# Three projection tiles of the next batch, moved up among the channel end and the token steps

## The chip, the cores and the metric

The kernel runs on one core of one Trainium2 chip. The metric is device time in microseconds (us). The engines are TensorE (PE in the rows, PEld for its weight loads), VectorE (DVE), ScalarE (ACT), GpSimd (POOL) and SyncE, whose queue of DMA issues is SPq. Each engine works through its own queue in the order in which the kernel wrote it, and waits at semaphores.

## The reference

Two cross-attention layers follow each other on x (4 batches, 1024 tokens, 320 features) with a short context. Layer 0 has 20 heads over 64 context rows. Layer 1 has 8 heads over 60 of those rows, and adds a second path: the last 4 context rows make channel queries that attend over all tokens of x, and the tokens' own small softmax spreads the result back.

```
# layer 0
q, k, v = x @ Wq, ctx @ Wk, ctx @ Wv
x = softmax(q k^T / sqrt(16)) v @ Wo + bo + x
# layer 1
hs = mha(x @ Wq, enc @ Wk, enc @ Wv)                    # 8 heads, 40 wide
ca_q1 = einsum('btc,th->bch', ca, Wq_ca)[:, indices, :]  # channel queries
ca_hs1 = mha(ca_q1, x, x)                               # channel attention over the tokens of x
ca_hs2 = mha(ca_hs1 @ Wq, ca @ Wk_ca, ca @ Wv_ca)       # 4 keys
x = (hs + ca_hs2) @ Wout + b_out + x
```

## The kernel before, in words

A batch is worked in two halves of 512 tokens. Features lie on the partitions in three tiles (128, 128, 64). A float32 product is made of several float32r products, each operand split into a high and a low part: a projection tile is eight matmuls of 128x512.

The order of all work is written out by hand as lists of steps: START (opening: context, first half of batch 0), STEADY (a loop that runs three times) and LAST (the second half of the last batch). A step is a name with its arguments. Each engine has a function for each name it takes part in, and `run` calls them in the order of the list; so a step's place in the list is its place in the queue of every engine at once. In STEADY the second entry of a step says whether it belongs to the batch at hand (0) or to the next (1). One turn finishes layer 1 and the channel path of a batch while it works layer 0 of the next batch and the first half of that batch's layer 1.

Results go through PSUM banks in two rings: layer 0 uses banks 0 to 2, layer 1 and the channel path banks 4 to 6; banks 3 and 7 hold sums. A `Ring` gives each named tile a position; position modulo three is its bank, and two semaphores per bank count how often it was filled and read. `wait_free` lets TensorE write a tile when the one before it in its bank was read, `wait_full` lets a reader start. In the kernel before, the second ring numbers the tiles of the next batch first, which is the true order as long as every such tile comes after all tiles of the batch at hand.

The steps that the change touches, in one turn:

- `channel_end` (the last products of the channel attention), `maxima0` 3 and `shift0` (row maxima of layer 0 for the softmax shift, TensorE with VectorE, then DMAs by SyncE).
- The token steps: `tokens` (TensorE transposes CO_sb, VectorE normalises into hs), `tokens_back` (transposes back, ScalarE copies), `token_scores` (TensorE, then VectorE takes the maximum m and difference d), `token_softmax` (ScalarE exponential e, VectorE s, r, p and the split P), `spread` (TensorE, ScalarE casts P3S), `final` (TensorE; VectorE adds into x1T; SyncE stores x1T to out_T, lines 555 and 556).
- `attend0` parts 0 to 3: the ten score tiles of layer 0 and their exponentials on ScalarE (line 713); part 4 takes the sums over them on TensorE (line 1246).
- `project1`: the three projection tiles q of layer 1. TensorE does eight matmuls a tile from X1H and X1L, ScalarE casts to q1H (line 754), VectorE subtracts to q1L (line 1007) and frees the bank; SyncE then sends part of q1 to GS (line 545).
- `handover`: ScalarE copies X into x1T (line 747) for the next batch. It waits until the stores of the same half of x1T have landed:

```python
R0.wait_read(act, b, "wo", s, 2)
act.wait_ge(out_done[s], b * 32 + 1)
nc.scalar.copy(x1T[:, :, half(s)], X[:, :, half(s)]).then_inc(x1_here, 1)
```

- `naturals`: TensorE transposes x1T (line 1293), after the handover; ScalarE copies.
- `load1` and `blocks1`: the packed keys of the next batch for layer 1, and GpSimd's block tables of them.

Of the kernel before, what the change touches and what calls it, by code (L numbers as in the profile page):

```python
# [69 lines left out]
class Ring:  # L70
# [42 lines left out]

    def wait_before(self, eng, b, s, *name):

        if s:
            self.wait_read(eng, b, *name)
        else:
            eng.wait_ge(self.free[(len(self.names) - 1) % len(self.banks)], b * self.per + 1)
# [52 lines left out]
def names_of(steps):  # L172

    for name in ring1_order(steps):
        if name[0] == "fin":
            yield from ((*name, t) for t in range(3))
        else:
            yield name


START = [("clear",), ("load_first", 0), ("keys", 0), ("store_keys",), ("load_first", 1), ("split_query",), ("split0", 0, 0), ("load0", 0),
# [12 lines left out]
         ("maxima0", 0, 1, 3), ("naturals", 0, 0, 0), ("naturals", 0, 0, 1), ("naturals", 0, 0, 2),  # L194
# [27 lines left out]
          ("channel_values", 0, 11), ("maxima0", 1, 1, 2), ("channel_end", 0), ("maxima0", 1, 1, 3), ("shift0", 1, 1),  # L222
          ("tokens", 0), ("tokens_back", 0),
          ("token_scores", 0), ("token_softmax", 0), ("attend0", 1, 1, 0),
          ("spread", 0), ("final", 0, 0), ("attend0", 1, 1, 1), ("final", 0, 1), ("project1", 1, 0, 0),
# [36 lines left out]
def layers(nc, a, scr, out):  # L262

    with ExitStack() as ctx:
# [11 lines left out]
        R1.last = {n: i for i, n in enumerate(names_of(FIRST_HALF + LAST))}  # L276
        assert set(R1.last) == set(R1.turn)
# [184 lines left out]
        def _(sp):  # L462
# [67 lines left out]
            def load1(b):  # L530

                R1.wait_before(sp, b, 0)
                sp.dma_start(KT1[:], keys_of(b, 1)).then_inc(pack1_here, 16)
                sp.dma_start(TOK[:], scratch("TOK", b)).then_inc(pack1_here, 16)
                sp.dma_start(V1[:], scratch("V1", b)).then_inc(pack1_here, 16)
                sp.dma_start(A3[:], scratch("A3", b)).then_inc(pack1_here, 16)
                sp.dma_start(VW[:].bitcast(F32), scratch("VW", b)).then_inc(pack1_here, 16)
# [111 lines left out]
        def _(act):  # L649
# [99 lines left out]
            def project1(b, s, t):  # L749

                if t == 0:
                    R1.wait_before(act, b, s, "wo", 0, 2)
                R1.wait_full(act, b, "q", s, t)
                nc.scalar.copy(q1H[:, t], R1.bank("q", s, t)[:]).then_inc(q1_hi, 1)  # L754
# [81 lines left out]
        def _(dve):  # L836
# [173 lines left out]
            def maxima1(b, s, qt):  # L1010
                if qt == 0:

                    R1.wait_before(dve, b, s, "maxT", 0)
# [79 lines left out]
            run(dve, {"clear": clear, "keys": keys, "split_query": split_query, "values0_of": values0_of,  # L1093
# [10 lines left out]
        def _(pe):  # L1104
# [162 lines left out]

            def normalize0(b, s):
# [167 lines left out]
            run(pe, {"keys": keys, "split_query": split_query, "values0_of": values0_of, "context_keys": context_keys,  # L1436
# [159 lines left out]
```

## Time and profile before

| | |
|---|---|
| median of 3 runs | 724.0 us (721.18 to 724.91) |
| the profiled execution | 722.94 us, its span 721.2 us |
| TensorE busy | 628.0 us, 87% of the span |
| VectorE, ScalarE, GpSimd busy | 365.9, 292.7, 92.3 us |
| mean granted TensorE clock | 0.942 |

The span runs from the first to the last instruction of the profiled execution; start times in the rows count from its start. A granted clock of 1.00 is 2.4 GHz, of 0.50 it is 1.2 GHz. An idle time in square brackets is the time that the engine stood just before the row, with the instruction that ended it.

### The profile page before, as it was taken

The page shows a single profiled execution, that of the slowest core. Times are in us where ns is not written, and L with a number is a line of the kernel's source. Part 1 is how long each engine was busy: PE and PEld are TensorE (multiplying, and loading weights), DVE is VectorE, ACT ScalarE, POOL GpSimd, SP SyncE. Part 2 cuts the span into 40 slices and gives each one's busy share as a digit, 9 for nine tenths or more (in the row PEclk, how much of TensorE's full clock was granted, in tenths as well). Part 3 has the DMA queues.
Part 4 walks back from the last instruction along what each step waited for, and adds up shares of the span by engine and source line. Part 5 has one row for each costly group of instructions (what it writes and reads, how often), then busy time and mean ns, then how long its engine had stood idle before and what let it go on. Part 6 is the DMA issues. An engine that isn't in the chain of part 4 may idle for free.

```text
span 721.2 us, 10646 instructions
## 1 busy us (share of the span) xinstructions
PE 628.0 (87%) x3670; PEld 417.5 (58%) x3670; DVE 365.9 (51%) x658; ACT 292.7 (41%) x586; POOL 92.3 (13%) x78
## 2 busy tenths in 40 slices
PE   3887894998999988899999988899999988899795
PEld 2755472676556656576556656576546656565462
DVE  5543480464763444454763354455772445366503
ACT  1321542543425544352434635352445535433171
POOL 5330410005020003004020003013020003000000
PEclk9969896999989989999999989999999979999996
DMA  8944433014300324114200324014200332000002
GB/s 254 241 121 150 123 108 78 2 29 110 76 1 2 76 55 132 40 30 117 69 1 1 82 69 133 18 32 123 60 1 1 99 103 56 1 12 1 0 1 73
DMA packets 35276, 48.38 MB, mean 67 GB/s; under 512 B 13139, under 2 KB 17667, under 8 KB 35232
## 3 DMA queue, kind: packets, MB, share of 16 engines
q1 hardware_dynamic: 33984, 43.03, 22.2%
q0 software_dynamic: 1248, 4.72, 2.2%
q8 instruction: 33, 0.54, 0.3%
q14 instruction: 11, 0.09, 0.0%
HBM read 17.85 MB, written 9.60 MB: 38 GB/s over the span
## 4 chain that ended last, share of the span: by engine, by line
PE 61%; DVE 13%; SPq 6%; DMA 6%; issue 6%; ACT 6%; DVEq 0%; ACTq 0%
PE bank L1166 44%; PE bank L1378 6%; SPq L504 4%; DVE cmax L1047 4%; PE bank L1246 3%; DMA loaded_EX<-in_EX 2%; DVE nmax L943 2%; DMA QS<-nmaxT 2%; PE bank L1237 1%; ACT recH L721 1%; DMA scratch_KT<-early_kT0L 1%; DVE nmax L1015 1%; PE bank L1293 1%; PE bank L1209 1%; PE bank L1422 1%
## 5 line engine op out<-in xcount | busy, mean ns | idle before, releaser
L802 ACT ACTIVATE PO<-bank 128x384 f32<-128x384 f32 x128 | 54.0, 500 | 35.1 <-PE bank L1166 34.8
L713 ACT ACTIVATE loaded_P<-bank 128x512 f32<-128x512 f32 x80 | 43.4, 597 | 60.7 <-PE bank L1166 60.3
L1047 DVE TENSOR_REDUCE cmax<-bank 128x1 f32<-128x512 f32 x96 | 59.7, 679 | 7.4 <-PE bank L1166 7.2
L943 DVE TENSOR_REDUCE nmax<-bank 128x8 f32<-128x512 f32 x64 | 40.7, 683 | 28.7 <-PE bank L1166 28.6
L639 POOL TENSOR_TENSOR XL<-X_sb,XH 128x1024 fp32r<-128x1024 f32 x8 | 18.8, 2351 | 260.2 <-ACT XH L685 260.2
L1378 PE MATMUL bank<-PO,X1N_sb 128*64 128x192 f32 x512 | 52.0, 335 | 0.0
L1166 PE MATMUL bank<-GS_sb,CAS_sb 96*128 96x512 f32 x96 | 42.5, 476 | 7.3 <-DVE cmax L1047 4.0
L1166 PE MATMUL bank<-QS,KS_sb 116*128 116x512 f32 x80 | 33.6, 496 | 17.0 <-issue 8.3
L1378 PEld LDWEIGHTS bank<-PO,X1N_sb 128*64 128x64 f32 x512 | 32.6, 136 | 14.3 <-issue 9.4
L995 DVE SCALAR_TENSOR_TENSOR X_sb<-bank,bo_sb,X_sb 128x512 f32<-128x512 f32 x24 | 18.0, 750 | 42.4 <-PE bank L1166 42.3
L1166 PE MATMUL bank<-CAS_sb,GS_sb 97*128 97x384 f32 x128 | 36.6, 375 | 2.2 <-ACT PO L802 1.8
L721 ACT ACTIVATE recH<-rec,group_rows 128x128 fp32r<-128x128 f32 x64 | 20.4, 392 | 39.8 <-DVE rec L1021 39.8
L1166 PE MATMUL bank<-PO,V_sb 128*128 128x512 f32 x80 | 36.4, 601 | 0.0
L1007 DVE TENSOR_TENSOR q1L<-bank,q1H 128x512 fp32r<-128x512 f32 x24 | 16.6, 692 | 37.9 <-ACT q1H L754 37.9
L1166 PEld LDWEIGHTS bank<-GS_sb,CAS_sb 96*128 96x128 f32 x96 | 18.3, 193 | 30.2 <-DVE cmax L1047 12.2
L692 ACT CAST q0H<-bank 128x512 fp32r<-128x512 f32 x24 | 14.1, 586 | 52.6 <-PE bank L1166 52.6
L1166 PEld LDWEIGHTS bank<-QS,KS_sb 116*128 116x128 f32 x80 | 16.6, 217 | 28.1 <-issue 12.6
L1166 PE MATMUL bank<-XH,Wq0H 128*128 128x512 f32 x72 | 26.7, 426 | 6.8 <-DVE Wq0L L874 6.8
L773 ACT ACTIVATE PO<-bank 128x512 f32<-128x512 f32 x32 | 19.2, 599 | 32.6 <-PE bank L1166 32.6
L593 POOL TENSOR_TENSOR KB1H_sb<-KT,mKB_sb 128x256 fp32r<-128x256 f32 (+1 forms) x12 | 6.5, 544 | 198.9 <-DMA VW_sb<-scratch_VW 189.4
L1166 PEld LDWEIGHTS bank<-CAS_sb,GS_sb 97*128 97x128 f32 x128 | 22.1, 188 | 15.6 <-ACT PO L802 7.7
L754 ACT CAST q1H<-bank 128x512 fp32r<-128x512 f32 x24 | 14.2, 591 | 40.3 <-PE bank L1166 40.3
(172 smaller groups left out, 1306.3 us busy)
## 6 DMA issues: line engine op xcount, KB each, us to landing
QS<-q0H SPq DMA_DIRECT2D x176, 64.0 KB, 2.0
X_sb<-in_xT POOLq DMA_DIRECT2D x6, 768.0 KB, 6.5
QS<-q0L SPq DMA_DIRECT2D x64, 64.0 KB, 2.0
out_T<-x1T SPq DMA_DIRECT2D x8, 512.0 KB, 2.9
X_sb<-in_xT SPq DMA_DIRECT2D x2, 768.0 KB, 9.2
QS<-nmaxT SPq DMA_DIRECT2D x8, 160.0 KB
scratch_V<-early_V SPq DMA_DIRECT2D x1, 1280.0 KB, 7.4
V_sb<-scratch_V SPq DMA_DIRECT2D x4, 320.0 KB, 3.2
```

The lines of the kernel that those rows point to most:

```text
L504: sp.dma_start(QS0[seg, p].bitcast(F32), x.bitcast(F32)).then_inc(stack_here, 16)
L639: nc.gpsimd.tensor_tensor(XL[:], X[:, 0:2, half(s)], XH[:, 0:2].bitcast(F32), ALU.subtract)\
L713: R0.read(nc.scalar.activation(P0[:, i], R0.bank("sT", s, i)[:], ACT.Exp, scale=SCALE0), "sT", s, i)
L721: nc.scalar.activation(recH[:, c], rec[:], ACT.Copy, scale=group_rows[:, c:c + 1]).then_inc(rec_hi, 1)
L773: R1.read(nc.scalar.activation(P1[:, p], R1.bank("sT", s, p)[:], ACT.Exp, scale=SCALE1), "sT", s, p)
L802: R1.read(nc.scalar.activation(PCA[:, n % CSLOTS], R1.bank("csT", p, kt)[:, 0:PC], ACT.Exp, scale=SCALE1), "csT", p, kt)
L943: R0.read(nc.vector.tensor_reduce(nmax0[:, qt, 8 * t:8 * t + 8], R0.bank("max", s, qt, t)[:].rearrange("p (h k) -> p h k", k=NK), axis=AX. ...
L995: R0.read(nc.vector.scalar_tensor_tensor(x, R0.bank("wo", s, t)[:], bo0[:, t:t + 1], x, ALU.add, ALU.add), "wo", s, t)
L1047: R1.read(nc.vector.tensor_reduce(cmax2[:, m, s:s + 1], R1.bank("cmax", m, s)[:], axis=AX.X, op=ALU.max), "cmax", m, s)
L1166: last = nc.tensor.matmul(ring.bank(*name)[0:rows, 0:cols], lhsT, rhs, start=(i == 0), stop=(i == len(parts) - 1))
L1246: last = nc.tensor.matmul(sums0[32 * c:32 * c + 32, 0:P], OH0[:, p], P0[:, p, P * c:P * c + P], start=(p == 0), stop=(p == PAIRS0 - 1))
L1378: last = nc.tensor.matmul(sums1[64 * i:64 * i + 64, 0:C], X1N[:, kt, head:head + 64], PCA[:, n % CSLOTS, C * i:C * i + C], start=(kt == 0) ...
```

## The change

In STEADY the three `project1` steps of the next batch's first half leave their places behind the finals and go ahead: the first right behind `channel_end`, the second behind the last `maxima0`, the third between `tokens` and `tokens_back`. The parts of `attend0` move by one step: part 0 now stands ahead of `token_softmax`, part 1 ahead of `spread`, part 2 between the two finals. `handover` and `load1` follow the second final.

Since tiles of the next batch now come ahead of tiles of the batch at hand, the second ring numbers its tiles in the order of a turn, from the first tile of the next batch on. The first batch has no batch ahead of it, so eleven tiles and two more that would have been there are stood in for in START by `absent`: a wait and a semaphore increment on TensorE and on VectorE each, no work.

```diff
+    def absent(self, *name):
+        k = self.at[name] % len(self.banks)
+        return self.full[k], self.free[k]
...
+PASSED = [("cnT", 0), ("cnT", 1), ("cs3",), ("cexp", 0), ("cexp", 1), *(("fin", s, t) for s in range(2) for t in range(3))]
...
-          ("channel_values", 0, 11), ("maxima0", 1, 1, 2), ("channel_end", 0), ("maxima0", 1, 1, 3), ("shift0", 1, 1),
+          ("channel_values", 0, 11), ("maxima0", 1, 1, 2), ("channel_end", 0), ("project1", 1, 0, 0), ("maxima0", 1, 1, 3),
...
-        R1.last = {n: i for i, n in enumerate(names_of(FIRST_HALF + LAST))}
+        order = [(n, ahead) for name, ahead, *which in STEADY for n in names_of([(name, *which)])]
+        first = [ahead for _, ahead in order].index(1)
+        R1.turn = R1.at = {n: i - first if ahead else len(order) - first + i for i, (n, ahead) in enumerate(order)}
+        R1.last = R1.turn | {n: len(order) - first + i for i, n in enumerate(names_of(LAST))}
...
             def load1(b):
-                R1.wait_before(sp, b, 0)
+                R1.wait_last(sp, b, "fin", 1, 2)
...
             def project1(b, s, t):
                 if t == 0:
-                    R1.wait_before(act, b, s, "wo", 0, 2)
+                    if s:
+                        R1.wait_read(act, b, "wo", 0, 2)
+                    else:
+                        R1.wait_last(act, b, "wo", 1, 2)
...
             def scores1(b, s, p):
-                    R1.wait_before(act, b, s, "wo", 0, 2)
+                    if s:
+                        R1.wait_read(act, b, "wo", 0, 2)
+                    else:
+                        R1.wait_last(act, b, "fin", 1, 2)
...
+            def absent(*name):
+                R1.wait_full(dve, -1, *name)
+                dve.sem_inc(R1.absent(*name)[1], 1)
...
+            def absent(*name):
+                R1.wait_free(pe, -1, *name)
+                pe.sem_inc(R1.absent(*name)[0], 1)
```

`maxima1` on VectorE has its gate renamed in the same way, to the last `maxT` tile.

TensorE's queue in a turn, from the last maxima of layer 0 (KB0H_sb) over the shift (nmax0) and the token transposes (CO_sb) to the transposes back (hs); before:

```order
L1166 MATMUL bank1<-KB0H_sb,q0H 128x512
L1166 MATMUL bank2<-KB0H_sb,q0H 128x512
L88 REGISTER_ALU
L1199 MATMUL bank0<-KB0H_sb,q0H 128x256 x2
L105 REGISTER_ALU
L1209 MATMUL bank1<-ident_sb,nmax0 20x128 x4
L1397 REGISTER_ALU
L1401 MATMUL bank6<-ident_sb,CO_sb 97x128 x4
L1401 MATMUL bank4<-ident_sb,CO_sb 97x128 x4
L1411 MATMUL bank5<-ident_sb,hs 128x97 x2
```

The end of the same stretch of TensorE's queue now, from the last maxima's final pair to the transposes back:

```order
L1224 MATMUL bank0<-KB0H_sb,q0H 128x256 x2
L1191 MATMUL bank5<-X1H,W1H 128x512 x2
L1191 MATMUL bank5<-X1H,W1L 128x512 x3
L1191 MATMUL bank5<-X1H,W1H 128x512
L1191 MATMUL bank5<-X1L,W1H 128x512 x2
L105 REGISTER_ALU
L1234 MATMUL bank1<-ident_sb,nmax0 20x128 x4
L1426 REGISTER_ALU
L1430 MATMUL bank6<-ident_sb,CO_sb 97x128 x4
L88 REGISTER_ALU
L1430 MATMUL bank4<-ident_sb,CO_sb 97x128 x4
L88 REGISTER_ALU
```

The eight matmuls on X1H and X1L are the second tile q; the first stands in the same form ahead of the maxima, the third right behind the last row, ahead of the transposes of hs.

ScalarE's queue around the token softmax (e3 is its exponential, loaded_P0 the exponentials of layer 0, P3S the casts after the spread); before:

```order
L820 ACTIVATE e3<-d3 97x64
L713 ACTIVATE loaded_P0<-bank2 128x512
L96 REGISTER_ALU
L713 ACTIVATE loaded_P0<-bank0 128x512
L713 ACTIVATE loaded_P0<-bank1 128x512
L713 ACTIVATE loaded_P0<-bank2 128x512
L96 REGISTER_ALU
L825 CAST P3S<-bank5 96x512
L825 CAST P3S<-bank6 96x512
```

And now:

```order
L725 ACTIVATE loaded_P0<-bank2 128x512
L96 REGISTER_ALU
L725 ACTIVATE loaded_P0<-bank0 128x512
L725 ACTIVATE loaded_P0<-bank1 128x512
L725 ACTIVATE loaded_P0<-bank2 128x512
L105 REGISTER_ALU
L838 ACTIVATE e3<-d3 97x64
L96 REGISTER_ALU
L725 ACTIVATE loaded_P0<-bank0 128x512
L725 ACTIVATE loaded_P0<-bank1 128x512
L843 CAST P3S<-bank6 96x512
L843 CAST P3S<-bank4 96x512
```

Four exponentials of layer 0 went from behind e3 to ahead of it, two more to ahead of the casts.

ScalarE's queue from the casts P3S to the copy x1T (the handover); before:

```order
L825 CAST P3S<-bank6 96x512
L96 REGISTER_ALU
L713 ACTIVATE loaded_P0<-bank0 128x512
L713 ACTIVATE loaded_P0<-bank1 128x512
L119 REGISTER_ALU
L754 CAST q1H<-bank4 128x512
L754 CAST q1H<-bank5 128x512
L713 ACTIVATE loaded_P0<-bank2 128x512
L96 REGISTER_ALU
L713 ACTIVATE loaded_P0<-bank0 128x512
L746 ISA
L747 COPY x1T<-X_sb 128x3x512
```

And now:

```order
L843 CAST P3S<-bank4 96x512
L725 ACTIVATE loaded_P0<-bank2 128x512
L96 REGISTER_ALU
L725 ACTIVATE loaded_P0<-bank0 128x512
L758 ISA
L759 COPY x1T<-X_sb 128x3x512
```

The two casts q1H and two exponentials that stood ahead of the copy are gone from here; two exponentials are left.

## Rows read from the trace of the kernel before

**Rows 1.** The page, part 4: shares of the chain that ended last.
```profile
PE 61%; DVE 13%; SPq 6%; DMA 6%; issue 6%; ACT 6%; DVEq 0%; ACTq 0%
```

**Rows 2.** Instructions in time (start, length, engine, line), first turn, 255 to 263.
```profile
255.90 0.73 PE L1166 MATMUL bank<-KB0H_sb,q0H 128*128 128x512 f32 x2
...
256.43 1.29 DVE L943 TENSOR_REDUCE nmax<-bank 128x8 f32<-128x512 f32 x2 [0.17 <-PE bank L1166]
...
257.64 0.68 DVE L951 TENSOR_REDUCE nmax<-bank 128x8 f32<-128x512 f32 x1
...
258.37 1.05 PE L1209 MATMUL bank<-ident_sb,nmax 128*20 128x128 f32 x8 [1.51 <-DVE nmax L951]
...
260.86 0.47 PE L1411 MATMUL bank<-ident_sb,hs 97*128 97x97 f32 x3 [0.39 <-DVE hs L1064]
...
261.96 1.53 PE L1422 MATMUL bank<-A_sb,PO 128*97 128x32 f32 x12
```

**Rows 3.** The same view, first turn, 264 to 271.
```profile
264.04 0.26 ACT L820 ACTIVATE e<-d 97x64 f32<-97x64 f32 x1 [1.58 <-DVE d L1072]
264.20 2.04 ACT L713 ACTIVATE loaded_P<-bank 128x512 f32<-128x512 f32 x4
...
265.87 0.94 PE L1166 MATMUL bank<-EX_sb,P 97*96 97x512 f32 x2 [0.48 <-DVE P L1084]
...
267.88 1.88 DVE L1091 TENSOR_TENSOR x1T<-bank,x1T 128x512 f32<-128x512 f32 x3 [2.07 <-PE bank L1166]
...
270.58 0.60 SPq L556 DMA_DIRECT2D out_T<-x1T  x1
```

**Rows 4.** The same view, first turn, 273 to 289.
```profile
273.50 0.42 PEld L1166 LDWEIGHTS bank<-X1H,W1H 128*128 128x128 f32 x2
...
273.98 0.59 ACT L754 CAST q1H<-bank 128x512 fp32r<-128x512 f32 x1 [3.73 <-PE bank L1166]
...
274.60 0.69 DVE L1007 TENSOR_TENSOR q1L<-bank,q1H 128x512 fp32r<-128x512 f32 x1 [2.71 <-ACT q1H L754]
...
275.35 0.66 PEld L1166 LDWEIGHTS bank<-QS,KS_sb 116*128 116x128 f32 x3
...
277.23 1.49 ACT L747 COPY x1T<-X_sb 128x1536 f32<-128x1536 f32 x1
...
278.95 1.79 POOL L593 TENSOR_TENSOR KB1H_sb<-KT,mKB_sb 128x256 fp32r<-128x256 f32 x3 [63.73 <-DMA VW_sb<-scratch_VW]
279.10 0.49 PE L1293 MATMUL bank<-ident_sb,x1T 128*128 128x128 f32 x3
...
279.52 2.39 PE L1246 MATMUL bank<-loaded_P,OH_sb 128*32 128x128 f32 x80
...
288.79 1.82 PE L1306 MATMUL bank<-KB1H_sb,q1H 128*128 128x192 f32 x12
```

**Rows 5.** DMA issues of 268 to 277: KB each, median us to landing.
```profile
out_T<-x1T SPq DMA_DIRECT2D x2, 128.0 KB, 2.8
```

**Rows 6.** Stretches: length, busy time of PE, PEld, DVE, ACT, POOL, clock, DMA.
```profile
12.00:18.00 6.00, 0.00 (x0) 0.00 (x0) 4.95 (x4) 1.31 (x1) 4.47 (x3) 1.00 1.05 350
70.00:72.00 2.00, 0.00 (x0) 0.00 (x0) 0.00 (x0) 0.81 (x1) 0.00 (x0) 0.90 0.50 175
...
266.00:268.00 2.00, 1.76 (x4) 0.84 (x5) 0.12 (x1) 1.31 (x3) 0.00 (x0) 0.54 0.00 0
272.00:274.00 2.00, 2.00 (x8) 1.57 (x8) 0.00 (x0) 0.02 (x1) 0.00 (x0) 0.75 0.93 306
```

**Rows 7.** Instructions in time: layer 0's sums in the opening and in turn one.
```profile
72.85 1.14 PE L1246 MATMUL bank<-loaded_P,OH_sb 128*32 128x128 f32 x16 [5.30 <-ACT loaded_P L713]
...
211.31 4.15 PE L1246 MATMUL bank<-loaded_P,OH_sb 128*32 128x128 f32 x80
```

**Rows 8.** The same view, opening: TensorE ahead of layer 0's scores, second half.
```profile
116.61 0.77 PE L1166 MATMUL bank<-QS,KS_sb 116*128 116x512 f32 x1 [8.35 <-issue]
```

More of the change, by code:

```diff
@@ L192 @@
          ("project0", 0, 1, 2), ("handover", 0, 0), ("project1", 0, 0, 0), ("maxima0", 0, 1, 0),
[1 row of a table removed]
-         ("maxima0", 0, 1, 3), ("naturals", 0, 0, 0), ("naturals", 0, 0, 1), ("naturals", 0, 0, 2),
+         ("project1", 0, 0, 1), ("maxima0", 0, 1, 1), ("absent", "cnat", 0), ("absent", "cnat", 1),
+         ("project1", 0, 0, 2), *(("absent", *n) for n in PASSED), ("maxima0", 0, 1, 2), ("maxima0", 0, 1, 3),
+         ("naturals", 0, 0, 0), ("naturals", 0, 0, 1), ("naturals", 0, 0, 2),
          ("naturals", 0, 0, 3), ("shift0", 0, 1), ("maxima1", 0, 0, 0), ("maxima1", 0, 0, 1), ("maxima1", 0, 0, 2),
@@ L221 @@
           ("channel_values", 0, 9), ("maxima0", 1, 1, 1), ("channel_values", 0, 10),
-          ("channel_values", 0, 11), ("maxima0", 1, 1, 2), ("channel_end", 0), ("maxima0", 1, 1, 3), ("shift0", 1, 1),
-          ("tokens", 0), ("tokens_back", 0),
-          ("token_scores", 0), ("token_softmax", 0), ("attend0", 1, 1, 0),
-          ("spread", 0), ("final", 0, 0), ("attend0", 1, 1, 1), ("final", 0, 1), ("project1", 1, 0, 0),
[2 rows of a table removed]
[3 rows of a table added]
+          ("spread", 0), ("final", 0, 0), ("attend0", 1, 1, 2), ("final", 0, 1), ("handover", 1, 0), ("load1", 1),
[2 rows of a table added]
           ("attend0", 1, 1, 5), ("rec_split0", 1, 1), ("attend0", 1, 1, 6), ("normalize0", 1, 1), ("naturals", 1, 0, 1),
@@ L275, in layers @@
                   [sem(f"l1_bank{i}_read") for i in range(3)])
-        R1.last = {n: i for i, n in enumerate(names_of(FIRST_HALF + LAST))}
-        assert set(R1.last) == set(R1.turn)
+        order = [(n, ahead) for name, ahead, *which in STEADY for n in names_of([(name, *which)])]
+        first = [ahead for _, ahead in order].index(1)
+        R1.turn = R1.at = {n: i - first if ahead else len(order) - first + i for i, (n, ahead) in enumerate(order)}
+        R1.last = R1.turn | {n: len(order) - first + i for i, n in enumerate(names_of(LAST))}
+        assert set(R1.last) == set(R1.turn) == set(R1.names)
         sums0, sums1 = bank[3], bank[7]
@@ L1011, in maxima1 @@
                 if qt == 0:
-                    R1.wait_before(dve, b, s, "maxT", 0)
+                    if s:
+                        R1.wait_read(dve, b, "maxT", 0)
+                    else:
+                        R1.wait_last(dve, b, "maxT", 1)
                 R1.wait_full(dve, b, "max", s, qt)
@@ L1091, in final @@
                     R1.read(nc.vector.tensor_tensor(x, R1.bank("fin", s, t)[0:r], x, ALU.add), "fin", s, t)
-            run(dve, {"clear": clear, "keys": keys, "split_query": split_query, "values0_of": values0_of,
+            run(dve, {"absent": absent, "clear": clear, "keys": keys, "split_query": split_query, "values0_of": values0_of,
                       "context_keys": context_keys, "tokens_split": tokens_split, "context_queries": context_queries,
@@ L1434, in final @@
                     products(R1, b, ("fin", s, t), FT[t], [(VW[:, P * t:P * t + FT[t]], P3S[:, s])])
-            run(pe, {"keys": keys, "split_query": split_query, "values0_of": values0_of, "context_keys": context_keys,
+            run(pe, {"absent": absent, "keys": keys, "split_query": split_query, "values0_of": values0_of, "context_keys": context_keys,
                      "context_queries": context_queries, "context_values": context_values,
```

7 rows, old and new, of tables (START, STEADY) are left out of this document.

## The prediction

> **What bounds the kernel now.** I read the page first: the chain that ended last is TensorE's for 61% of the span and VectorE's for 13% [rows 1]. TensorE runs its queue in the written order, so a wait in one place pushes back all that follows. Then I followed the first steady turn in order of time, from the end of the channel work (255.9 us) to the sums of layer 0 (279.5). The other two turns have the same rows, so one stands for three.
>
> The reader is to see four things there. TensorE waits between the last maxima and the shift (1.51 us, VectorE still reduces) and waits a little at each token step [rows 2]. The softmax of the tokens runs through ScalarE and VectorE from 264.04 to the spread at 265.87 [rows 3]. From about 266 to 273 the granted clock is at its lower level, 1.2 GHz [rows 6]. And three projection tiles, the part that the change moves, fill TensorE between the finals and the natural tiles: that stretch is when the output of the first half travels to memory, so ScalarE's copy x1T (the handover) starts at 277.23 with no wait in front of it [rows 4].
>
> **The change, step by step, in one turn.**
>
> 1. First tile. It goes ahead of the last maxima and starts at 255.9 in their place. One tile takes TensorE 1.85 us (weight loads at 273.50 and, for what follows the tile, 275.35) [rows 4]. Cast 0.59 and subtraction 0.69 follow [rows 4], and on VectorE the subtraction is now queued ahead of the three reductions of the last maxima: 255.9 + 1.85 + 0.2 for the last result + 0.59 + 0.69 is 259.25. The reductions took 256.43 to 258.32 [rows 2], 1.89 us, and now end near 261.2. The shift, which waits for them, starts at 261.25 instead of 258.37: 2.9 late.
>
> 2. Second tile, 258.5 to 260.35: inside that longer wait, no cost.
>
> 3. Third tile. Shift and token transposes run 258.37 to 260.47 (0.39 before 260.86) [rows 2], 2.1 us, so the tile starts near 263.35 and ends at 265.2. The transposes back were at 260.86 and are now at 265.2: 4.3 late. The token scores want the bank that this tile holds until its cast and subtraction are done: about 265.4 + 0.59 + 0.69 = 266.7 instead of 261.96, 4.75 late.
>
> 4. The first scores of layer 0 now come ahead of the token softmax on ScalarE. Before, e started 0.55 after the token scores' end (263.49 to 264.04) and the four exponentials behind it [rows 3]. Now the score tiles follow the token scores (266.7 + 1.5), their four exponentials, 2.04 us, begin 0.4 later near 268.6, and e stands behind them: about 270.7 instead of 264.04, 6.7 late.
>
> 5. From e to the end of the first three adds into x1T took 264.04 to 269.76 [rows 3], its tail at half clock. I move that block whole and take off 0.3, half of what the full clock could give on its few matmuls: adds end near 276.2 (275.9 to 276.5). The second output transfer is issued 0.82 after the adds (270.58) [rows 3] and lands 2.8 later [rows 5]: 279.8.
>
> 6. Here a wait appears that the old order hid. The handover needs this landing, because it overwrites x1T; before, the landing (273.4) lay 3.8 us ahead of the copy at 277.23, behind the three tiles. Now nothing is left between the finals and the natural tiles but two score tiles. ScalarE waits until 279.8, copies for 1.49 [rows 4], and the first natural tile starts near 281.3 instead of 279.10: 2.2 late (1.9 to 2.55). Queued behind the copy on ScalarE are the last two exponentials; behind the natural tile on TensorE the sums and everything after.
>
> 7. Clock. TensorE then stands still from about 277 to 281.3. In the opening a wait of 5.30 us ahead of the same sums [rows 7] had the clock fall inside it: no work from 70 to 72, granted clock 0.90 on the mean [rows 6], and the rest ran low. At the lower level the sums take 4.15 us [rows 7] against 2.39 [rows 4], 1.8 more. I take 1.8; the ends are 0 (no fall) and 3.5, what the low stretch of 266 to 273 costs (6.9 us at half rate) [rows 6].
>
> On this point a page speaks against the change. The Trainium skill, TensorE: Matmul & The Clock Gate, section What's actually happening, says that the throttled level is the default and only activity releases it, so a new standstill in each turn would restart low each time. The trace agrees at 70 to 72, but not at 12 to 18, where TensorE did nothing and the recorded clock stayed at 1.00 [rows 6]. By the rule the cost of step 7 is there; by the row of 12 to 18 it would be 0, which is the first rival below.
>
> A page also has a price for the landing. The Trainium skill, DMA: Bandwidth & Descriptors, section Latency and other measured facts, puts the fixed cost of a transfer at about 2 us; with that in place of 2.8 the estimate of the whole would come out 2.4 us lower. The row of this very transfer is used.
>
> Parts at nothing. Moving load1's release and the gates of scores1 and maxima1 to another tile of the ring names the same events. The loads of load1 slip with the finals by some 6 us, so the Pool's key blocks begin near 285 instead of 278.95; the maxima that need the first three of them (1.79 us) come at 288.79 plus the delay [rows 4], so cover of some 4 us stays. The three GS transfers now go out ahead of the outputs on SyncE, behind the third tile at 266.7 and well before the outputs are ready. The thirteen placeholder handshakes run once, in the opening, where TensorE stands 8.35 us ahead of its next scores [rows 8] for SyncE's transfers; with 1.3 us for the third tile's cast and subtraction they would have to take over 0.54 us each to show. Should each take as long as a 0.69 subtraction it costs 1.9 once; I take 0. The last batch keeps its order and only renames banks: 0.
>
> Sum: 2.2 + 1.8 = 4.0 us a turn, three turns 12.0. The profiled execution took 722.9 (span 721.2 and 1.7 around it), 1.1 under the median of the runs, 724.0; so 734.9, said as 735. Its own range is 728.6 (three times 1.9) to 743 (three times 2.55 + 3.5, and 1.9).
>
> **Rivals.**
>
> *The clock stays up in the new standstill.* For it: the idle 12 to 18 at 1.00, and the three tiles keep the stretch before it denser than it was. Against it: the fall in the opening's wait. Then 722.9 + 3 x 2.2 = 729.5.
>
> *Late, but paid back elsewhere.* Low stretches also hit the sums of the other half, as at 211.31 [rows 7]; a shifted phase may move two of the three turns out of that, 1.8 each. From 729.5 that leaves about 726, within 0.5% (which is about what a measurement of this kernel can tell from no change). Against it: nothing in the change aims there, and a shift may as well bring such a stretch.
>
> *The handover does not wait: faster.* Place: ScalarE's copy x1T. If the outputs have landed when the two exponentials before it end, near 275.9, the copy ends at 277.4 and the natural tile starts 1.65 earlier than before; three turns give 5, so 718. It decides at the end of the first adds: they would have to be done by 272.2, 3.7 us before my figure, so both the 2.0 of the exponentials ahead of e and much of the 2.9 at the shift would have to be hidden. For it: TensorE's own work in the stretch is the same and its small waits do get filled. Against it: those delays follow from queue order on VectorE and ScalarE. The line between gain and loss is a copy start at 277.6.
>
> **How the numbers follow.** Forecast 0.50 (0.06 of it above 743), clock stays up 0.27, paid back 0.13, faster 0.10. The predicted time is 735. The range 722 to 743 leaves out the faster case and the top of the forecast, some 0.16; the forecast and the first rival alone span 728.6 to 743. Slower by over 0.5%: 0.50 + 0.27 = 0.77; within 0.5%: 0.13; faster: 0.10.
>
> **What would show it.** In the changed profile: the shift some 2.9 us after where it was, counted from the end of the channel work; e directly behind four exponentials; out_T's second transfer issued near 277 of this turn's time; an idle ScalarE ahead of the copy x1T of about 4 us; TensorE idle ahead of the first natural tile by as much; its start 25.4 us after 255.9 instead of 23.2; the sums at 4.15 or 2.39. The prediction is wrong if the copy follows the exponentials without a wait, if the natural tile comes less than 23.2 after the channel work, or if the time is gained in the opening or the last batch.

## The result, and the profile after

The changed kernel takes 737.8 us (median of 4 runs, 733.9 to 743.8) against 722.6 us (median of 4, 720.4 to 724.9): slower, ratio 1.0192 with a 95% interval of 1.0148 to 1.0235. The forecast was 735. The profiled execution of after took 743.84 us, the slowest of its four (span 741.8), that of before 722.94 (span 721.2). So the two traces differ by 20.6 us where the medians differ by 15.2, and numbers read from the traces are somewhat large. Of all executions in this document one, of 715.8 us in run 11, counts as slow and is left out.

The chain that ended last, by engine (answers [rows 1]): VectorE's share rises from 13% to 16%, DMA's from 6% to 7%.

```profile
PE 57%; DVE 16%; ACT 7%; DMA 7%; SPq 6%; issue 6%; DVEq 0%; ACTq 0%
```

The first steady turn in order of time (start, length, engine, line, tile; idle time before it and what ended it in brackets). The first row is the start of the first projection tile, right behind the channel work; it answers 255.90 of [rows 2], and these two times are called the anchor from here on. The natural tile and the sums answer 279.10 and 279.52 of [rows 4].

```profile
253.83 0.74 PE L1191 MATMUL bank<-X1H,W1H 128*128 128x512 f32 x2
...
259.16 1.05 PE L1234 MATMUL bank<-ident_sb,nmax 128*20 128x128 f32 x8 [0.63 <-DVE nmax L969]
...
264.51 1.55 PE L1451 MATMUL bank<-A_sb,PO 128*97 128x32 f32 x12 [0.90 <-DVE q1L L1029]
...
268.57 0.25 ACT L838 ACTIVATE e<-d 97x64 f32<-97x64 f32 x1
...
270.39 1.17 PE L1191 MATMUL bank<-EX_sb,P 97*96 97x512 f32 x2 [1.43 <-DVE P L1109]
...
272.63 1.88 DVE L1116 TENSOR_TENSOR x1T<-bank,x1T 128x512 f32<-128x512 f32 x3 [2.30 <-PE bank L1191]
...
275.33 0.56 SPq L568 DMA_DIRECT2D out_T<-x1T  x1
...
278.12 1.47 ACT L759 COPY x1T<-X_sb 128x1536 f32<-128x1536 f32 x1 [3.12 <-DMA out_T<-x1T]
...
279.72 0.90 PE L1322 MATMUL bank<-ident_sb,x1T 128*128 128x128 f32 x3 [3.28 <-ACT x1T L759]
280.55 4.17 PE L1271 MATMUL bank<-loaded_P,OH_sb 128*32 128x128 f32 x80
...
284.80 0.96 DVE L980 RECIPROCAL rec<-bank 128x128 f32<-128x128 f32 x1 [8.15 <-PE bank L1271]
...
286.57 4.74 DVE L988 SCALAR_TENSOR_TENSOR recL<-rec,group_rows,recH 128x128 fp32r<-128x128 f32 x4 [0.82 <-ACT recH L733]
...
288.42 2.75 POOL L605 TENSOR_TENSOR CAS_sb<-TOK_sb,mCAS_sb 96x1536 fp32r<-96x1536 f32 x1
...
295.12 1.82 PE L1335 MATMUL bank<-KB1H_sb,q1H 128*128 128x192 f32 x12
```

The copy x1T (the handover) now waits for the landing of the store, with 3.12 us of idle ScalarE in front of it; the first natural tile comes 25.89 us after the anchor (279.72 less 253.83) where it was 23.20 in [rows 2, 4]; the sums take 4.17 instead of 2.39. The wait is there in each of the three turns, which the view of the copy's line shows (idle time before it, times):

```profile
L759 ACT COPY x1T<-X_sb x8: 1472/1473/1480, 93.1 to 655.0; 128x1536 f32<-128x1536 f32 x8
its engine sat idle before it (us, times) until:
  DMA out_T<-x1T: 9.4, 3
```

And the low clock, which before lasted from about 266 to 273 [rows 6], begins at 267.2 of this turn and lasts until 284.2, some 17 us, and so in every turn (stretch, length, busy time of PE, PEld, DVE, ACT, POOL, then granted clock):

```profile
267.00:285.00 18.00, 12.77 (x106) 8.54 (x110) 5.28 (x13) 7.82 (x15) 0.30 (x1) 0.53 0.39 120
437.00:455.00 18.00, 12.71 (x93) 8.26 (x95) 5.30 (x14) 8.29 (x15) 0.00 (x0) 0.53 0.41 124
605.00:623.00 18.00, 12.72 (x107) 8.45 (x110) 5.27 (x13) 7.90 (x15) 0.00 (x0) 0.53 0.38 120
```

Where the 20.6 us of the two traces lie: the opening is 2.1 shorter (anchor 253.83 for 255.90); the three stretches from anchor to reciprocals are 4.9, 4.9 and 4.3 longer, 14.0 in all; from the reciprocals of the first turn to its second handover 3.6 are lost once more; and the first attention of the other half is 1.5 and 3.7 longer in the first two turns, at a low clock. That gives 20.7; the stretches left over are each within 0.7 of before, both ways, and cancel.

### The profile page after: what moved, and what is told of

Read it like the earlier page. It is cut to its first block, busy times and chain, and to the rows that moved or that the text cites. A ratio compares the mean times of both kernels' runs of the same rounds, so it can differ in the third digit from the quotient of the medians.

```text
span 741.8 us, 10677 instructions
## 1 busy us (share of the span) xinstructions
PE 637.3 (86%) x3670; PEld 426.2 (57%) x3670; DVE 368.1 (50%) x658; ACT 293.0 (39%) x586; POOL 93.3 (13%) x78
## 3 DMA queue, kind: packets, MB, share of 16 engines
q1 hardware_dynamic: 33984, 43.03, 21.5%
## 4 chain that ended last, share of the span: by engine, by line
PE 57%; DVE 16%; ACT 7%; DMA 7%; SPq 6%; issue 6%; DVEq 0%; ACTq 0%
PE bank L1191 41%; PE bank L1407 6%; SPq L516 4%; PE bank L1271 4%; DVE cmax L1072 3%; DVE nmax L961 2%; DMA loaded_EX<-in_EX 2%; DMA QS<-nmaxT 2%; DMA loaded_Wq<-in_Wq 1%; PE bank L1262 1%; DVE x1T L1116 1%; PE bank L1322 1%; DMA out_T<-x1T 1%; ACT recH L733 1%; DVE nmax L1040 1%
## 5 line engine op out<-in xcount | busy, mean ns | idle before, releaser
L980 DVE RECIPROCAL rec<-bank 128x128 f32<-128x128 f32 x8 | 7.7, 957 | 58.8 <-PE bank L1271 58.8
L1271 PE MATMUL bank<-loaded_P,OH_sb 128*32 128x128 f32 x640 | 29.5, 363 | 6.8 <-ACT loaded_P L725 6.8
L1191 PE MATMUL bank<-XH,Wq0H 128*128 128x512 f32 x72 | 26.8, 427 | 7.5 <-DVE Wq0L L892 7.5
L1191 PE MATMUL bank<-KB0H_sb,q0H 128*128 128x512 f32 x64 | 26.0, 476 | 6.8 <-DVEq L976 2.8
L1271 PEld LDWEIGHTS bank<-loaded_P,OH_sb 128*32 128x32 f32 x640 | 25.0, 150 | 11.7 <-ACT loaded_P L725 7.3
L791 ACT ACTIVATE PO<-bank 128x512 f32<-128x512 f32 x32 | 19.1, 598 | 31.9 <-PE bank L1191 31.9
```

What stands on the lines that cost most here:

```text
L1191: last = nc.tensor.matmul(ring.bank(*name)[0:rows, 0:cols], lhsT, rhs, start=(i == 0), stop=(i == len(parts) - 1))
L1271: last = nc.tensor.matmul(sums0[32 * c:32 * c + 32, 0:P], OH0[:, p], P0[:, p, P * c:P * c + P], start=(p == 0), stop=(p == PAIRS0 - 1))
```

## The experiments

Twelve kernels ran. Ratios are to the kernel before, in runs of the same chip; 0.001 is 0.7 us. The chip differs between groups of runs, so runs are best compared by their ratios. "CAS away" is the edit of the fifth run. The code shown is abridged.

| run | edit of | median us | ratio, 95% interval |
|---|---|---|---|
| the changed kernel | | 737.8 | 1.0192 (1.0148 to 1.0235) |
| 1 no landing | after | 732.9 | 1.0108 (1.0063 to 1.0154) |
| 2 cover | after | 736.7 | 1.0153 (1.0100 to 1.0205) |
| 3 third tile back | after | 732.6 | 1.0116 (1.0072 to 1.0161) |
| 4 first scores back | after | 741.2 | 1.0229 (1.0169 to 1.0289) |
| 5 CAS away | after | 735.6 | 1.0202 (1.0137 to 1.0268) |
| 6 cover, CAS away | after | 724.1 | 1.0002 (0.9974 to 1.0030) |
| 7 CAS away | before | 718.6 | 0.9918 (0.9884 to 0.9953) |
| 8 warm | after | 734.0 | 1.0151 (1.0100 to 1.0202) |
| 9 first scores back, CAS away | after | 732.0 | 1.0111 (1.0077 to 1.0145) |
| 10 late handover, CAS away | after | 720.4 | 0.9954 (0.9917 to 0.9990) |
| 11 waits filled, CAS away | new order | 708.6 | 0.9764 (0.9671 to 0.9856) |
| 12 no landing, CAS away | after | 721.0 | 0.9969 (0.9941 to 0.9997) |

**Run 1: no landing.**

```diff
 def final(b, s):                                   # SyncE
-    R1.wait_read(sp, b, "fin", s, 2)
+    if s: R1.wait_read(sp, b, "fin", s, 2)
+    src = x1T[..half 1..] if s else <constant Wo0H, same shape>
 def handover(b, s):                                # ScalarE
     act.wait_ge(out_done[s], b * 32 + 1)
+    if s == 0: R1.wait_last(act, b, "fin", 0, 2)
```

> The changed kernel, with the landing taken off the handover: for the first half of each batch the output transfers are issued without waiting for the adds and read a constant weight tile (so that half of the output is not the reference's), and the copy x1T waits for the third add alone. Theory (the landing is what the old order hid): the copy starts near 274.8 instead of 278.12 of the first turn, the idle 3.1 us ahead of it goes, the sums start near 277.3 instead of 280.55: 3.2 us a turn, 738 - 10 = 728, and near 722.6 if the clock no longer stays low through the sums (4.17 back to 2.39, 1.8 a turn). Rival (the late token steps are the loss, and the landing only shows it): something else is as late, the sums start within 1 us of 280.55 and the time stays at 735 to 738.

Measured 732.9, ratio 1.0108. In its trace the copy starts at 275.26 without a wait and the reciprocals at 279.80, 5.0 earlier than in after, yet over the whole run only some 6 us were gained (1.0192 to 1.0108) where the reciprocals alone promised 15. So the landing was a wait on the path, as the theory says, and something behind the reciprocals took most of the gain back. Neither account had that. The trace shows two things there, in each turn: TensorE waits 0.7 to 1.4 us for the key blocks, which come late with load1, and VectorE's split q0H takes 3.1 us beside GpSimd's product CAS:

```profile
286.40 1.85 PE L1339 MATMUL bank<-KB1H_sb,q1H 128*128 128x192 f32 x12 [1.13 <-POOL KB1H_sb L607]
...
288.61 3.08 POOL L607 TENSOR_TENSOR CAS_sb<-TOK_sb,mCAS_sb 96x1536 fp32r<-96x1536 f32 x1
289.11 3.12 DVE L1016 TENSOR_TENSOR q0H<-loaded_P,q0H 64x512 fp32r<-64x512 f32 x1
```

**Run 2: cover.** The wait stays, but other work stands beside it.

```diff
-("final", 0, 1), ("handover", 1, 0), ("load1", 1), ("attend0", 1, 1, 3),
-("naturals", 1, 0, 0), ("attend0", 1, 1, 4), ..., ("attend0", 1, 1, 5),
+("final", 0, 1), ("load1", 1), ("attend0", 1, 1, 3),
+("handover", 1, 0), ("attend0", 1, 1, 4), ..., ("attend0", 1, 1, 5), ("naturals", 1, 0, 0),
```

> The changed kernel, with the handover behind part 3 of the first attention and the first natural tile behind part 5, so that the last scores, the sums and the values stand on TensorE while the outputs land. Theory: the landing stays where it is but delays no one; the sums start near 277.0 instead of 280.55 and the reciprocals come 3.5 us earlier, less 0.5 to 0.9 for the natural tile that now stands later: 738 - 8 to 10.5 = 727.5 to 730, and 722 to 725 if the clock comes back for the sums. Rival (late token steps are the loss): 735 to 738.

Measured 736.7: by the time alone the rival would have won. The trace says otherwise. Its first turn, in order of time, and one stretch (columns as above):

```profile
279.19 0.96 DVE L980 RECIPROCAL rec<-bank 128x128 f32<-128x128 f32 x1 [2.61 <-PE bank L1271]
...
287.92 3.08 POOL L605 TENSOR_TENSOR CAS_sb<-TOK_sb,mCAS_sb 96x1536 fp32r<-96x1536 f32 x1
...
288.42 3.12 DVE L1012 TENSOR_TENSOR q0H<-loaded_P,q0H 64x512 fp32r<-64x512 f32 x1
...
291.60 0.80 PE L1191 MATMUL bank<-q0H,Wo0L 128*128 128x512 f32 x1 [2.45 <-DVE q0H L1012]
```

```profile
290.00:302.00 12.00, 9.74 (x26) 7.00 (x27) 4.83 (x6) 1.18 (x2) 1.80 (x2) 0.57 0.21 66
```

The reciprocals come 5.6 us earlier than in after. Then VectorE's split q0H, which takes 0.69 us in run 6, takes 3.12 and ends with GpSimd's product CAS (287.92 + 3.08 = 291.00, the split 291.54); TensorE stands 2.45 behind it and then runs at a clock of 0.57 to 302. This is the same product that lies beside recL in the first turn of after.

**Run 3: the third tile back.**

```diff
-("tokens", 0), ("project1", 1, 0, 2), ("tokens_back", 0), ... ("attend0", 1, 1, 3), ("naturals", 1, 0, 0),
+("tokens", 0), ("tokens_back", 0), ... ("attend0", 1, 1, 3), ("project1", 1, 0, 2), ("naturals", 1, 0, 0),
```

> One part undone: the third projection tile stands again between the last finals (behind the last scores) and the first natural tile; the first two stay where the change put them. Theory: the transposes back come 1.9 us earlier and the token scores 2.5, so that everything up to the landing moves forward by about 2.5, and the tile's 1.85 us covers most of what is left of the wait: idle ahead of the copy 3.1 falls below 1, first natural tile near 277.2 instead of 279.72, 2.5 us a turn, 738 - 7.5 = 730; 725 if the clock recovers for the sums. Rival (the gain of the tile inside the token steps is real, the loss lies in the two others): no more than 1 us a turn, 735.

Measured 732.6, 5.5 us by the ratios where 7.5 were expected. The natural tile came 23.95 after the anchor, 1.9 earlier than in after. One expectation was wrong: ScalarE's idle time ahead of the copy stayed at 3.13, as the landing moved with the finals; what the tile covered was TensorE's wait, 3.28 to 0.74. With the tile in that place the sums also took 2.39 to 2.40 in all three turns, at full clock. In this run too CAS lay on VectorE's splits, in all three turns (2.6 to 3.3 us for two splits that take 1.28).

**Run 4: the first scores back behind the softmax.**

```diff
-("token_scores", 0), ("attend0", 1, 1, 0), ("token_softmax", 0), ("attend0", 1, 1, 1),
+("token_scores", 0), ("token_softmax", 0), ("attend0", 1, 1, 0), ("attend0", 1, 1, 1),
```

> One part undone: the first part of layer 0's attention (four scores and their exponentials) stands behind the token softmax again, so that e comes straight after d. Theory: e 2.0 us earlier (266.6 instead of 268.57), the finals, the landing and the copy 2.0 earlier with it while the idle ahead of the copy stays near 3.1: 738 - 6 = 732. Rival (the landing is bound by the transfers, not by the finals' time): no change, 737.

Measured 741.2: no gain, and if anything a loss (the intervals of the two ratios overlap). The first step went as forecast: e starts 12.8 after the anchor instead of 14.7. But VectorE's recL took long in this run, with GpSimd's product beside it:

```profile
286.74 4.28 DVE L988 SCALAR_TENSOR_TENSOR recL<-rec,group_rows,recH 128x128 fp32r<-128x128 f32 x4 [1.09 <-ACT recH L733]
```

```profile
287.86 2.75 POOL L605 TENSOR_TENSOR CAS_sb<-TOK_sb,mCAS_sb 96x1536 fp32r<-96x1536 f32 x1
```

It was so in two of its turns, in one of after. From here the working theory had two parts: the landing and the standstill are the first loss, and GpSimd's CAS, which load1 makes late, is what strikes behind it.

**Run 5: CAS away.** GpSimd waits ahead of its last product until the first half's shift tile is read; behind that VectorE reads banks or is idle.

```diff
 def build(ready, b, products, late=None):          # GpSimd
     if i: pool.wait_ge(ready, b * len(products) + i)
+    if late and i == len(products) - 1: late()     # R1.wait_read(pool, b, "maxT", 0), in the loop
```

> The changed kernel, with GpSimd's last product of blocks1 (CAS, 2.75 us) held back until ScalarE has read the first half's shift tile (maxT), where VectorE has no operation with two inputs in SBUF. Theory (GpSimd's long product stops a VectorE operation that reads two SBUF tensors for as long as it runs): in the changed kernel CAS falls on recL in the first turn (4.74 us against 1.2) and barely touches it in the other two, so recL becomes 1.2 to 2.4 in all turns and the time falls by about 3.5 us, at most 5.5: 732.5 to 734.5. Rival (recL is long for another reason, the low clock or the shorter key products): 737 to 738, recL unchanged in the first turn.

Measured 735.6, ratio 1.0202: no gain by the time, within what these runs can tell. In its trace recL is 2.1 to 2.2 in all turns (GpSimd's key products still run beside it), and the stretch from reciprocals to the second handover in the first turn is 31.9 instead of 35.9 us, so the collision with CAS is gone; but after pays it in only one turn of three in its profiled execution, and the gain in time is smaller than the 3.5 us forecast, or nothing.

**Run 6: cover and CAS away.**

> The cover run (handover and first natural tile behind the sums and the first values, measured 736.7) with CAS held back as well. In the cover run the reciprocals came 5.6 us earlier than in the changed kernel (279.19 for 284.80), and VectorE's split of q0H then stood 3.12 us under CAS, with TensorE idle 2.45 and at the low clock until 302. Theory (the landing was the loss, the collision gave it back): split 0.7 again, 2.4 us a turn and 1.5 of clock, 736.7 - 7 to 12 = 725 to 730. Rival (the stage behind is bound by the late loads and key products, CAS only stands in them): another wait takes its place, 734 to 737.

Measured 724.1, 12.6 below run 2 (10.9 by the ratios): a little better than the end of the theory's range. The split is 0.69 again, and the stretch behind runs at full clock:

```profile
291.26 0.69 DVE L1018 TENSOR_TENSOR q0H<-loaded_P,q0H 64x512 fp32r<-64x512 f32 x1
```

```profile
288.00:303.00 15.00, 12.50 (x83) 9.34 (x85) 6.63 (x11) 5.61 (x11) 4.07 (x4) 1.00 0.16 52
```

**Run 7: the kernel before, CAS away.**

> The kernel before the change, with CAS held back in the same way. There CAS fell on recL in each of the three turns (2.55 to 2.81 us against 1.23). Theory: recL 1.23, the spread of the reciprocals 1.2 us earlier, 1.4 a turn: 722.6 - 4 = 718.5. Rival (the 1.4 us are hidden by other waits, or given back by the later load of X behind CAS): 721.5 to 723.

Measured 718.6, ratio 0.9918. The longest of the 64 instructions of recL, by the view of its line (shortest, median, longest in ns), is 2019 in before, 2903 in after and 355 here:

```profile
L966 DVE SCALAR_TENSOR_TENSOR recL<-rec,group_rows,recH x64: 339/351/2019, 77.0 to 662.2; 128x128 fp32r<-128x128 f32 x64
```

```profile
L988 DVE SCALAR_TENSOR_TENSOR recL<-rec,group_rows,recH x64: 339/351/2903, 76.5 to 682.4; 128x128 fp32r<-128x128 f32 x64
```

```profile
L972 DVE SCALAR_TENSOR_TENSOR recL<-rec,group_rows,recH x64: 344/351/355, 77.3 to 657.0; 128x128 fp32r<-128x128 f32 x64
```

So the old order paid for the collision too: its recL takes 2.55 to 2.81 us in a turn, 1.2 here.

**Run 8: warm.** Ten matmuls of constants into the idle bank of the sums, ahead of the wait.

```diff
 def naturals(b, s, qt):                            # TensorE
     if qt == 0:
+        if s == 0: warm(b, 10)    # matmul(sums1[:, 0:384], E0[:, 0:128], Wo0H[.. 384 columns ..])
         pe.wait_ge(x1_here, b * 2 + (s + 2))
```

> The changed kernel with ten matmuls of 384 columns, of constant weights into the idle bank of the sums, ahead of the wait for the first natural tile: TensorE is busy in the standstill of 276.4 to 279.7, and nothing else changes. Theory (step 7 of the prediction: the standstill lets the clock fall, and the sums pay 1.8 us): the sums take 2.39 instead of 4.17 and the values behind them run at full clock, 1.8 to 2.5 a turn: 737.8 - 5.4 to 7.5 = 730 to 732.5. Rival 1 (the clock is low from 267 on for what came before, and the sums stay low): 737 to 738. Rival 2 (the ten overrun the wait, at the low clock 3.2 us): up to 1 us a turn slower, 741.

Measured 734.0, ratio 1.0151. ScalarE still waits 3.11 us for the landing, but TensorE is busy beside it, and the sums run at full clock:

```profile
276.68 2.46 PE L1449 MATMUL bank<-Wo0H,E_sb 128*128 128x384 f32 x10
280.16 0.54 PE L1323 MATMUL bank<-ident_sb,x1T 128*128 128x128 f32 x3 [1.02 <-ACT x1T L759]
280.63 2.39 PE L1271 MATMUL bank<-loaded_P,OH_sb 128*32 128x128 f32 x80
```

From shift to reciprocals the turn is 23.5 us instead of 25.6: the clock's share is 2.2 a turn in the trace. The time gained is 3 by the ratios and 3.8 by the medians, less than the 5.4 expected; CAS fell on VectorE's splits in all three turns of this run.

**Run 9: first scores back, CAS away.**

> The run with the first scores behind the token softmax (measured 741.2 where 732 was expected), with CAS held back until the first half's shift tile is read. In that run e did come 2 us earlier, and CAS fell on recL in two turns (4.0 and 3.9 us against 1.2) where in the changed kernel it did in one. Theory (step 4 was priced rightly, the collision ate it): recL below 2.5 in all turns, 741.2 - 6 to 8, so 733 to 735, and below the changed kernel with CAS held back (735.5) by 1 to 2. Rival (the later exponentials cost as much as the earlier e gains): 737 to 741.

Measured 732.0, a little better than expected: 9.2 below run 4 and 3.6 below run 5 (6.6 by the ratios). recL took at most 2.6. That is 1.2 to 2.2 us a turn, which the 2.0 of the prediction's step 4 fits; run 4 had hidden it.

**Run 10: late handover.** As run 6, with the copy behind part 6 of the attention and all four natural tiles behind the spread of the reciprocals.

> The changed kernel's order of tiles, with CAS held back, the handover behind part 6 of the attention (behind ScalarE's recH) and all four natural tiles behind the spread of the reciprocals. In the cover run with CAS held back (724.1) the copy x1T stood in ScalarE's queue ahead of the first values' copy and of recH and still waited 2 to 2.6 us for the landing. Theory (the landing alone still costs there): recH directly behind the reciprocals, 2 to 2.5 us a turn, 724.1 - 6 to 7.5 = 716.5 to 718, no better than the kernel before with CAS held back (718.6). Rival (the natural tiles are late for the maxima of the second layer): 722 to 724.

Measured 720.4: below run 6, short of the 716.5 to 718. The copy waits for no transfer any more; the low clock of 263 to 274 in this run's first turn stays.

**Run 11: waits filled.** The order that follows from the others:

```diff
+("channel_end", 0), ("maxima0", 1, 1, 3), ("project1", 1, 0, 0), ("shift0", 1, 1), ("tokens", 0),
+("tokens_back", 0), ("token_scores", 0), ("token_softmax", 0), ("project1", 1, 0, 1), ("attend0", 1, 1, 0),
+("spread", 0), ("final", 0, 0), ("attend0", 1, 1, 1), ("final", 0, 1), ("load1", 1), ("attend0", 1, 1, 2),
+("project1", 1, 0, 2), ("attend0", 1, 1, 3), ("attend0", 1, 1, 4), ...
```

> A version meant to beat both: the first projection tile behind the last maxima, in TensorE's wait of 1.5 us ahead of the shift; the second between the token scores and the first scores, in the time of the token softmax; the third ahead of the last scores, where it was before the change; first scores behind the softmax as before the change; handover, natural tiles and CAS as in the run with the late handover. Theory (a tile pays where TensorE waits longer than the tile takes and nobody waits for VectorE or ScalarE behind it): 1.5 us at the shift and about 1 at the softmax a turn against the kernel before with CAS held back: 718.6 - 7.5 = 711. Rival (the waits filled come back as later token steps or a later first natural tile): 718 to 720.

Measured 708.6, ratio 0.9764: it beats both kernels. Its first turn:

```profile
253.92 0.62 PE L1198 MATMUL bank<-X1H,W1H 128*128 128x512 f32 x2
...
255.87 1.05 PE L1241 MATMUL bank<-ident_sb,nmax 128*20 128x128 f32 x8
...
260.85 0.73 PE L1198 MATMUL bank<-X1H,W1H 128*128 128x512 f32 x2
...
264.56 0.63 PE L1198 MATMUL bank<-EX_sb,P 97*96 97x512 f32 x2
...
275.73 0.96 DVE L987 RECIPROCAL rec<-bank 128x128 f32<-128x128 f32 x1 [1.50 <-PE bank L1278]
```

```profile
254.00:276.00 22.00, 19.79 (x165) 14.19 (x167) 10.63 (x25) 10.07 (x22) 0.00 (x0) 0.92 0.38 110
```

The first tile ends and the shift starts with no idle time between them; the second stands in the softmax, and the spread follows without a wait. The last maxima start at 253.11 here (255.90 in [rows 2]); from them to the reciprocals it is 22.6 us instead of 26.1, at a clock of 0.92. Against run 10, which has the same handover and the same place of CAS, the new order is worth 11.8 us (13.8 by the ratios); how much of that is the two waits filled, and how much the clock, no run separates.

**Run 12: no landing, CAS away.**

> The changed kernel with CAS held back (735.6) and the landing taken off the handover as in the first run (the first half's output transfers leave early and read a constant tile, so that half of the output is not the reference's). Theory (landing and standstill at the low clock are the whole loss of the change, 4.9 us a turn as its trace shows from the channel end to the reciprocals; the first run, 732.9, kept most of it only because CAS then fell on VectorE's split of q0H): 735.6 - 10 to 14.7, so 721 to 725.5. Rival (the displaced token steps cost several us by themselves): 728 to 731.

Measured 721.0, ratio 0.9969. The copy and the sums of its first turn:

```profile
275.49 1.48 ACT L769 COPY x1T<-X_sb 128x1536 f32<-128x1536 f32 x1
...
277.92 4.09 PE L1281 MATMUL bank<-loaded_P,OH_sb 128*32 128x128 f32 x80
```

With the changed order of tiles untouched, taking off the landing alone gave 6 us, holding back CAS alone nothing measurable, and both together 16 (1.0192 to 0.9969). One hid the other. In this first turn the sums still run at the low clock (4.09); in the other two the low stretch ends at 439 and 599, ahead of them. Against run 7, the same cure on the old order, the changed order without the landing is 2.5 us (by the ratios 3.7) slower, so that little is left for the displaced token steps themselves. Some of even that goes with load1's lateness, as TensorE waits for the key blocks in two of the turns:

```profile
448.18 1.85 PE L1345 MATMUL bank<-KB1H_sb,q1H 128*128 128x192 f32 x12 [0.75 <-POOL KB1H_sb L609]
...
608.37 1.85 PE L1345 MATMUL bank<-KB1H_sb,q1H 128*128 128x192 f32 x12 [1.12 <-POOL KB1H_sb L609]
```

## Why the prediction was right or wrong

The direction, the place and the wait that the change opens were right. One part put at nothing failed (load1's slip), step 7 came near in size by another path than the one forecast, and other terms were somewhat small.

1. *First tile.* Forecast 5.35 from anchor to shift, measured 5.33.
2. *Second tile.* It stands inside that longer wait, of which 0.63 is left over.
3. *Third tile.* Token scores forecast 10.8 after the anchor (266.7 less 255.9), measured 10.7, and 0.90 of it is the wait for the subtraction that holds the bank. Run 3, which takes this tile back, is 5.5 us faster; but there the tile also covers the wait ahead of the natural tile and the sums run at full clock, so this is not the price of the step alone.
4. *Exponentials ahead of e.* Forecast e 14.8 after the anchor, measured 14.74. Run 9 against run 5 gives 3.6 to 6.6 for it; run 4 alone would have seemed to refute it, because of the collision with CAS.
5. *Adds and second transfer.* Issue forecast at 21.1 from the anchor, measured 21.5.
6. *The handover waits.* Shown in all three turns; the transfer issued at 275.33 lands when the copy starts, 2.79 later, which is the 2.8 of [rows 5]. The forecast said a standstill of about 4 us, it is 3.1 on ScalarE and 3.3 on TensorE. The natural tile is 2.7 late, 2.2 forecast: the term ran low by 0.5, as I had taken 0.3 off for the full clock on the way from e to the adds, and the low clock lay on it from the spread on (1.17 for 0.94 [rows 3]).
7. *Clock.* Sums 4.17, as forecast with 4.15; the term was a little small, 1.8 against 2.2, since the natural tile ran at the low clock too (0.90 for 0.49). But the path was another. The prediction let the clock fall in the standstill, as in the opening. In after it is low already when the standstill begins: it fell at 267.2, around the token softmax, much as the old order had it fall at 266.2. There it was back at 273.0, with TensorE busy and the projection tiles under way. Now TensorE runs out of work at 276.4 with the clock still low and stands, and the clock is back only at 284.2, near the end of the sums. The standstill in after, and the stretch from there to the reciprocals in run 8:

```profile
276.40:279.70 3.30, 0.04 (x1) 0.00 (x0) 0.24 (x1) 1.58 (x2) 0.00 (x0) 0.50 0.96 313
```

```profile
277.90:283.00 5.10, 4.08 (x94) 3.57 (x97) 0.00 (x0) 2.78 (x4) 0.00 (x0) 1.00 0.84 259
```

Run 8 shows that the standstill decides: there too the clock is low from 267.6 on, but with TensorE busy in the standstill it is back at 277.9, and the sums take 2.39. So in their old place the tiles not only covered the landing; they also kept TensorE busy until the clock was back.

So the 4.0 us a turn were 4.9, 4.9 and 4.3. The part that failed stands under "Parts at nothing": load1's slip of some 6 us was called free because the key blocks had 4 us of cover ahead of the maxima. In after that cover held (the six key products end at 288.3, the maxima run at 295.12); in runs 1 and 12, with the landing gone, TensorE does wait for them. What I did not follow was the last product in the same queue, CAS, which nobody waits for at this point: it starts 34.6 us after the anchor (288.42) instead of 26.8 (282.69 below, from before), 7.8 later, and ran into other VectorE work. In the profiled execution that cost 3.6 us in the first turn (recL 4.74 for 2.61, and the low clock behind it), and in the runs that removed or shortened TensorE's wait and left CAS where it was (1, 2, 3 and 8) it fell on VectorE's splits in all three turns. CAS and recL in before:

```profile
282.69 2.75 POOL L593 TENSOR_TENSOR CAS_sb<-TOK_sb,mCAS_sb 96x1536 fp32r<-96x1536 f32 x1
...
283.76 2.61 DVE L966 SCALAR_TENSOR_TENSOR recL<-rec,group_rows,recH 128x128 fp32r<-128x128 f32 x4 [0.82 <-ACT recH L721]
```

The prediction counted who waits for GpSimd and not what GpSimd stops.

That 735 came so near to 737.8 is in part luck: of the 20.6 us between the two traces 14.0 lie where the forecast put 12.0, and the other 6.6 are the balance of a shorter opening, the collision with CAS and the longer attention of the other half, all of which its sum had at nothing.

Also at nothing stood the opening. It came out 2.1 us shorter in the profile. But in run 7, which has the opening of the kernel before, it is 3.0 shorter too (shift at 255.37 for 258.37), so openings differ by that much without any change to them; no experiment was made on it. Of the 3.0, 1.8 lie at the sums of 211.31 [rows 7], which take 4.15 there and 2.39 in run 7. Nor is it settled why the first attention of the other half meets a low clock in some runs and not in others: run 12 has low stretches there in both of the first turns, run 5, which keeps the changed order as well, in neither. That stays open.

The rivals: the clock could not stay up in the new standstill, as it was low before it; no time was paid back in the other half, which lost 1.5 and 3.7 us more; the handover did wait. The rule by which the Trainium skill spoke against the change (TensorE: Matmul & The Clock Gate, section What's actually happening: only activity releases the lower level) came out, as far as these traces go: the recorded clock stayed at 0.50 through the standstill, and with TensorE busy there, in run 8, it came back.

## What to carry to other kernels

When work is pulled out of a place, ask first what it was hiding there: here three tiles covered a store's landing, and moving them to fill small waits opened one wait of 3 us, in which the low clock did not end. Follow every queue to its last instruction, also those that nobody waits for, since here a long GpSimd product delayed whatever VectorE operation with two inputs in SBUF it happened to fall on. When an experiment that removes a shown wait gains nothing, look in its trace for what took the wait's place before dropping the theory, and test both cures together.

## What the hardware showed

In these traces a VectorE operation with two inputs in SBUF stands still while CAS, a GpSimd product of inputs in SBUF, runs: recL's instruction takes up to 2903 ns against a median of 351, and the split q0H 3.12 us against 0.69, each ending just behind CAS. VectorE operations with one of their inputs from a bank do not. In the second turn of after, three of them run at 0.63 each under the same product:

```profile
459.32 2.75 POOL L605 TENSOR_TENSOR CAS_sb<-TOK_sb,mCAS_sb 96x1536 fp32r<-96x1536 f32 x1
```

```profile
460.05 1.88 DVE L1004 TENSOR_TENSOR loaded_P<-loaded_P,bank 128x512 f32<-128x512 f32 x3 [0.66 <-PE bank L1191]
```

The Trainium skill, SBUF — State Buffer, section Who interferes with whom, has this as a rule: VectorE's second SBUF input goes through the interface that GpSimd reads by, and whichever instruction starts first holds it to its end. These rows agree on both sides of the rule; that GpSimd waits as well is seen in CAS taking 3.08 instead of 2.75 in runs 1 and 2, where a split was under way when it began.

The recorded clock needs the lengths of the matmuls beside it. The prediction weighed 12 to 18 of the opening at 1.00 [rows 6]. In the same trace the projection right behind that standstill is recorded at 1.00 as well, from 18 to 24:

```profile
18.00:24.00 6.00, 5.26 (x13) 4.21 (x14) 1.37 (x2) 0.59 (x1) 3.78 (x6) 1.00 1.07 311
```

Yet a pair of its matmuls takes 1.06 us there, and a pair of the same form 0.62 a little later:

```profile
21.46 1.06 PE L1166 MATMUL bank<-XL,Wq0H 128*128 128x512 f32 x2
...
24.40 0.62 PE L1166 MATMUL bank<-XL,Wq0H 128*128 128x512 f32 x2
```

In after such a pair takes 1.05 at 21.99, and there the stretch is recorded at 0.50. By these lengths TensorE came out of that standstill at the lower level in both traces, and the reading of 1.00 at 12 to 18 should neither have been set against the rule in step 7 nor have carried a rival's chance.
